# Two more groups' down projections in split fp32r passes, and group 9's preparation spread over the second attention

**Profiler page.** How to read it: one execution, slowest core, us unless ns; L and a number is a source line. 1 busy time by engine, 2 the same in 40 slices (tenths; PEclk the granted TensorE clock), 3 DMA queues, 4 the chain that set the end, 5 groups by cost and what they waited for, 6 DMA issues and landing times.

```text
span 105.5 us, 1800 instructions; the slowest of 8 cores (104.0 to 105.5 us)
## 1 busy us (share of the span) xinstructions
PE 99.4 (94%) x546; PEld 76.3 (72%) x546; DVE 80.7 (76%) x212; ACT 71.5 (68%) x143; POOL 47.6 (45%) x61
## 2 busy tenths in 40 slices
PE   5799999999989999999999999987999999999990
PEld 2257676666757878688788888836888888897990
DVE  4357989767984689999494949963779999996951
ACT  5548597979871299989476664963189999664410
POOL 7771889999419301994040404130000899700000
PEclk9999999999999999999999999999999999999999
DMA  1889999999899997018899999999980000000001
GB/s 41 161 163 286 317 320 290 342 329 256 214 309 292 297 353 294 31 9 328 287 242 295 281 340 336 277 348 339 336 353 17 6 0 0 0 0 0 0 0 50
DMA packets 6778, 21.46 MB, mean 203 GB/s; under 512 B 881, under 2 KB 1778, under 8 KB 6770
## 3 DMA queue, kind: packets, MB, share of 16 engines
q1 hardware_dynamic: 6626, 21.23, 65.4%
q10 hardware_dynamic: 144, 0.13, 0.4%
HBM read 21.23 MB, written 0.13 MB: 202 GB/s over the span
## 4 chain that ended last, share of the span: by engine, by line
PE 91%; DMA 3%; DVE 1%; ACT 1%; issue 1%; SPq 0%
PE ps L1036 35%; PE ps L1059 15%; PE ps L1076 5%; PE ps L1048 5%; PE ps L893 5%; PE ps L880 5%; PE ps L925 4%; DMA mem<-in_mem 3%; PE ps L838 3%; PE ps L861 2%; PE ps L945 1%; PE ps L937 1%; PE ps L907 1%; PE ps L1101 1%; PE ps L904 1%; PE ps L948 1%
## 5 line engine op out<-in xcount | busy, mean ns | idle before, releaser
L348 POOL TENSOR_TENSOR w_lo<-raw,w_hi 128x512 fp32r<-128x512 f32 x19 | 33.2, 1769 | 38.7 <-ACT w_hi L445 38.7
L445 ACT ACTIVATE w_hi<-raw 128x512 fp32r<-128x512 f32 x48 | 27.4, 627 | 0.0
L348 DVE TENSOR_TENSOR w_lo<-raw,w_hi 128x512 fp32r<-128x512 f32 x33 | 25.5, 819 | 0.1
L1036 PE MATMUL ps<-w_hi,hT_hi 128*128 128x512 f32 (+2 forms) x52 | 22.1, 426 | 0.0
L1036 PE MATMUL ps<-w_lo,hT_hi 128*128 128x512 f32 (+2 forms) x52 | 20.5, 394 | 0.0
L746 DVE SCALAR_TENSOR_TENSOR arena<-arena,rout,ps 128x96 f32<-128x96 f32 (+10 forms) x59 | 15.2, 322 | 6.0 <-ACT arena L542 5.8
L1059 PE MATMUL ps<-w_down,unitT 128*128 128x256 f32 (+1 forms) x72 | 17.1, 381 | 0.0
L1036 PE MATMUL ps<-w_hi,hT_lo 128*128 128x512 f32 (+2 forms) x52 | 16.2, 392 | 0.0
L1059 PEld LDWEIGHTS ps<-w_down,unitT 128*128 128x128 f32 (+1 forms) x72 | 13.0, 190 | 1.7 <-issue 0.3
L542 ACT ACTIVATE arena<-ps,rstd 128x512 f32<-128x512 f32 (+1 forms) x13 | 8.7, 685 | 7.9 <-PE ps L1036 7.9
L624 DVE TENSOR_REDUCE neg_max<-ps 128x2 fp32r<-128x512 f32 x16 | 10.6, 689 | 3.1 <-PE ps L880 3.1
(11 more groups left out here) (166 smaller groups left out, 140.3 us busy)
## 6 DMA issues: line engine op xcount, KB each, us to landing
raw<-in_weights SPq DMA_DIRECT2D x26, 512.0 KB, 9.3
w_down<-in_weights SPq DMA_DIRECT2D x13, 512.0 KB, 10.4
late<-in_late SPq DMA_DIRECT2D x1, 224.0 KB, 5.6
proj<-in_proj ACTq DMA_DIRECT2D x1, 131.0 KB, 3.3
x<-in_x SPq DMA_DIRECT2D x1, 128.0 KB, 3.1
mem<-in_mem SPq DMA_DIRECT2D x1, 128.0 KB, 3.4
out_x<-x SPq DMA_DIRECT2D x1, 128.0 KB, 1.7
gather<-in_gather SPq DMA_DIRECT2D x1, 72.0 KB, 11.7
```

What stands on the lines that cost most here:

```text
L348: eng.tensor_tensor(piece("lo", j, p), piece("raw", j, p), piece("hi", j, p).bitcast(F32), ALU.subtract).then_inc(lo_done[who], 1)
L445: high = Splitter(act, "A", lambda o, i: act.activation(o, i, ACT.Copy))
L1036: m = pe.matmul(o, rows_part[:, k, :], weights_part[:, slot, b, k * UNITS:k * UNITS + n], start=(i == 0), stop=(i == len(steps) - 1))
```

**Old kernel.**

| | before |
|---|---|
| median of 2 runs | 107.26 us (106.92 to 107.59) |
| profiled execution | 107.27 us, span of its slowest core 105.5 us |
| spans of the cores | 104.0 to 105.5 us |
| TensorE (PE) busy | 99.4 us, 94% of the span |
| VectorE (DVE) busy | 80.7 us, 76% |
| ScalarE (ACT) busy | 71.5 us, 68% |
| chain that ended last | PE 91% |
| of it `ps L1059` (float32 down) | 15% |
| of it `ps L1076` (split down) | 5% |
| `for_second_layer`, seven VectorE instructions | 64.99 to 66.66 us |
| granted TensorE clock, all slices | 9 tenths or more |

**Computes.**

```python
x = x + xattn0(layernorm(x), ctx)              # 16 heads over features
x = x + ffn0(layernorm(x))                     # 16 experts x 176 units, top 4, and 704 shared units
x = x + xattn1(layernorm(x), ctx, mask)        # one head over 128 memory rows, D = 256
x = x + ffn1(layernorm(x))                     # 32 experts x 96 units, top 8

# ffn: g, u = h @ w_gate, h @ w_up
#      out  = sum over e of comb[:, e] * ((silu(g_e) * u_e) @ w_down_e)

# xattn1: scores = h @ ctx.T / sqrt(D), masked; out = softmax(scores) @ ctx
```

**Patch.** Groups 5 and 6 join the groups that are projected down by `down_split`. ScalarE rounds their down weights after the steps of groups 2 and 3, VectorE makes both low parts after group 3 and the low parts of the units of 5 and 6. The work for the second layer that does not hang on x goes from the first layer's end to after group 2. Of group 9's four pieces two are now split before the layer ends, the third between the root and the exponential (ScalarE) and behind the softmax's sums (VectorE), the fourth between the copy of the turned attention and the features.

```diff
-SPLIT_DOWN = (9, 10, 11, 12)
-DOWN_HIGH_AT = {7: (9,), 8: (10,), 9: (11,), 10: (12,)}
-DOWN_LOW_AT = {7: (9,), 8: (10,), 9: (11,), 10: (12,)}
+SPLIT_DOWN = (5, 6, 9, 10, 11, 12)
+DOWN_HIGH_AT = {2: (5,), 3: (6,), 7: (9,), 8: (10,), 9: (11,), 10: (12,)}
+DOWN_LOW_AT = {3: (5, 6), 7: (9,), 8: (10,), 9: (11,), 10: (12,)}
+PREPARED_AT, BETWEEN_SPLIT = 2, (2.5, 2.75)
@@ ScalarE
-            high.until(G0 + BETWEEN)
+            high.until(G0 + BETWEEN_SPLIT[0])
             act.preload_act_table_set("natural_log_exp_and_others")
...
             root(2)
+            high.until(G0 + BETWEEN_SPLIT[1])
             act.wait_ge(B["top"], 1)
...
             act.activation(attT[:, :], ps[5][:, 0:P], ACT.Copy).then_inc(B["pT_copied"], 1)
+            high.until(G0 + BETWEEN)
             features(B["hT_built"], R[1])
@@ VectorE, experts
                     for n in DOWN_LOW_AT.get(j, ()):
                         down_low(n)
+                    if j == PREPARED_AT:
+                        for_second_layer()
                 if last in SPLIT_DOWN:
                     unit_low(last)
-                if layer == 0:
-                    for_second_layer()
-                low.until(last + 1 + BETWEEN)
+                low.until(last + 1 + BETWEEN_SPLIT[0])
                 dve.wait_ge(F["down"], last + 1)
@@ VectorE, second attention
             link(dve.reciprocal(weight[:, 1:2], weight[:, 0:1]))
+            low.until(G0 + BETWEEN_SPLIT[1])
             features(B["hT_built"], R[1])
```

**After the run.** Change in run time: -0.53%.

| | before | after |
|---|---|---|
| median, all runs of both | 107.50 us (37 runs) | 107.04 us (38 runs) |
| ratio after / before | | 0.9947 (95%: 0.9928 to 0.9966) |
| profiled execution | 107.27 us, span 105.5 us | 106.57 us, span 104.7 us |
| experts of layer 1: first gate matmul to the addition to x | 35.52 to 35.56 us | 34.91 to 34.93 us |
| second attention: to the second layer's gate matmuls | 5.07 to 5.08 us | 5.07 to 5.08 us |

The ratio is a gain of 0.57 us (0.0053 of 107.5), with its interval 0.4 to 0.8 us. Ratios here leave out executions in which one die ran at a lower clock than the other or that were over 1.5% above the fastest. The three last rows are the lengths of stretches of the chain of waits, lowest and highest of the eight cores.

The account below looks back on a forecast made before the run. TensorE was taken to bound the first layer's expert stage, its matmuls following without a gap. 107.26 us less 0.6 for two cheaper down projections gave 106.66, plus 0.1 for collisions 106.75 us; range 106.2 to 107.4.

Parts of the forecast that it names:

- The main cause: First layer's experts: down projections of groups 5 and 6 take 1.42 us instead of 1.73 each, 0.6 us in all.
- the spread brings nothing of itself, but is needed: Layer boundary: two roundings (1.1 us) taken from before the table load let ScalarE be ready for the layer's earlier end.
- The fit of the roundings: Second attention: roundings of 0.55 us fit waits of 0.67 us before the exponential and the rounded rows; nothing won or lost.
- VectorE's delay: First layer's experts: VectorE scales group 6 about 1.5 us later, just as TensorE wants it.
- The 0.1 us given back for collisions: Allowance for small collisions, nowhere in particular: raises the forecast from 106.66 to 106.75 us.
- The prediction's own terms: VectorE, first layer: low parts about 3.7 us, second-layer work 1.7 us earlier, against 3 us idle in two periods.
- The rival: VectorE scales group 6 late, low parts delay the addition, roundings the exponential: 1.0 us cost, 107.7 us; no separate chance given.

**Why the prediction was right, and where its steps were off.**

The prediction was 0.5 us faster (107.26 to 106.75 us, within 2%). Over 37 and 38 runs the ratio was 0.9947, 0.57 us (0.4 to 0.8). The gain has one cause: two down projections at the end of the first layer's experts took 2.85 us of TensorE's time instead of 3.47. The absolute time, 107.04 us, lies 0.3 us above the forecast, mainly since the 107.26 it starts from is a median of two runs and that of 37 is 107.50.

**The main cause held.** The prediction added up the chain of waits, the work that ended last followed back through what released it: 1.73 us for the down projection of a group in float32, 1.42 us for one in three fp32r passes, two groups, 0.62 us. Measured, the two groups took 2.85 instead of 3.47 us, and the stretch from the first gate matmul to the addition to x fell from 35.53 to 34.92 us on all eight cores. With only one of the two groups changed it was 35.22 us, so each group is worth 0.3 us.

**That the spread brings nothing of itself, but is needed, held.** The spread is the earlier second-layer work on VectorE and the splits of group 9 moved into the second attention. With it alone, in two runs, every stretch was as before (35.53, 5.08 and 28.99 us). With group 9's splits all back ahead of the attention and the passes kept, 0.44 of the 0.61 us were lost: ScalarE made four roundings instead of two ahead of its table load, the copies of the turned rows came right behind the load where they had 0.61 us to spare, and TensorE waited for them. The change is worth its 0.6 us only as a pair.

**The fit of the roundings held.** The prediction put a rounding of 0.55 us into each of two waits of 0.67 us, with 0.1 us left. There were 0.16 and 0.15 us left, and the attention took 5.08 us before and after. A low part of VectorE that moved there too had no term in the prediction; it stands in a wait of 1.31 us, of which 0.51 us were left.

**VectorE's delay was oversized.** The step "VectorE will scale group 6 about 1.5 us later, just as TensorE wants it" failed in size. Counted from the first gate matmul it came 0.8 us later (30.35 against 29.54 us) and was done 0.52 us early. Only the four low parts of the down weights and the second-layer work stood ahead of it, 4.0 us from start to start against 3.0 us of idle time, and the low parts of the gate and up weights beside them took 0.15 us less. The low parts of the units came behind it and should not have been counted there. The prediction's own terms (3.7 and 1.7 us against 3.0) leave 2.4 us, so its 1.5 was not worked out from them. Nor would 1.5 us have been in time: before, the scaling ended 1.32 us ahead of its use (63.58 against 64.90 us), and a delay of 1.5 us would have held TensorE up by 0.2 us. The measured 0.8 us cost nothing; that this step did no harm to the forecast is luck.

**The 0.1 us given back for collisions is in no stretch of the trace.** The chain got the whole 0.61 us.

**The rival, half priced.** The way to the slower side was VectorE still making low parts when the accumulator is complete, at 1.0 us. With the second-layer work left at the layer's end just that happened: the addition came 1.20 us later than with the change, 0.6 us later than before. But the kernel took 1.8% longer than before (1.3 to 2.4%), not the 0.6% of that delay alone. TensorE's granted clock then fell from 1.00 to 0.50 for some microseconds on seven of eight cores, and beside the eighth, which kept 1.00, one of them took 1.1 us more for the attention and 1.4 us more for the second layer. The prediction's price for a miss had no term for the clock.

What stays open: the ratio of the first timing, 0.9947, and that of a later one of 12 runs, 0.9989 (0.9953 to 1.0024), overlap, and neither settles the gain finer than some tenths of a microsecond. The size is read from the stretches and from the mean span of the cores, 103.67 against 104.22 us in that later timing. The changed kernel had 104.00 us in its first timing, so only spans timed side by side compare.

**What to carry to other kernels.**

Where one engine's matmuls stand back to back in the chain of waits, a cheaper form of them is worth just the difference of their chain rows, provided that every engine that must be ready at the end of the stretch can be ready that much earlier. Here that was shown of one stretch; look for the engine's idle time there (0.19 us of ScalarE before, 0.61 us after two roundings had left). Work that must go somewhere goes into waits whose idle time, in the timeline, is longer than the work: 0.6 us of work into 0.67 us of waiting cost nothing. With eight cores whose start differs by 1.5 us, the time of the slowest hides a gain of half a per cent; compare the length of the changed stretch core by core.

**What the runs showed of the hardware.**

The cost of making TensorE wait between two dense stretches was larger than the wait: on one core 2.5 us, for a wait 1.2 us longer. With the second-layer work put back, TensorE idled 1.34 us ahead of the transposes of the second attention, where it had idled 0.15 us with the change:

```profile
68.30 0.53 PE L1011 MATMUL ps<-late,x 128*128 128x128 f32 x2 [0.15 <-DVE x L805]
```

On seven of eight cores its granted clock then went to 0.50, its 1.2 GHz level, for about 3 to 7 us, and matmuls took about twice as long: a pair of 128x128 records took 0.43 instead of 0.22 us. The eighth core had the same wait and kept 1.00. With only group 9's splits back ahead of the attention the waits ahead of the attention's scores were 0.34 and 0.26 us on a core that kept its clock, and yet 15 of 96 core spans show a fall (mean clock 0.97 or 0.98, 1.6 us longer). With the whole change 0 of 96 did in one timing and 6 of 312 in another, so the change does not quite exclude it. Where in the kernel those 6 fell is not recorded. The Trainium skill, "TensorE: Matmul & The Clock Gate", Part 1, tells of such a gate with these two levels, set by how busy the engine has been of late. These runs agree as to the two levels, 1.00 and 0.50 of full clock, and the fall came behind more idle time; it came on seven cores and not on the eighth, which had the same waits. Why that core was spared stays open.
